# Norm sums two tiles wide and a rearranged norm chain in the FFN stage; attention's row-maximum units in another order

**Trace summary.** The page is one execution under the profiler, slowest core; times in us unless marked ns, Lnnn a source line. Parts: engine busy times, 40 slices in busy tenths (PEclk is TensorE's granted clock), DMA queues, the critical chain, the costliest instruction groups (busy, mean ns, idle before and its releaser), DMA issues. The chain is left out here.

```text
span 3565.6 us, 50576 instructions
## 1 busy us (share of the span) xinstructions
PE 3347.2 (94%) x18588; PEld 1944.4 (55%) x18588; DVE 2086.2 (59%) x4451; ACT 1651.5 (46%) x3086; POOL 2116.2 (59%) x1523
## 2 busy tenths in 40 slices
PE   6999997999999999999999999999999899969775
PEld 5888885544444444444444444444443688844332
DVE  3223225766666666666666666666663456645554
ACT  2111110565555655565565556556566112217653
POOL 2444342566676666766766766766677455524775
PEclk9999996999999999999999999999999899989887
DMA  4443435010110110110110110110200443422221
GB/s 150 132 140 118 136 108 154 25 49 25 49 49 25 49 49 25 49 49 26 49 49 25 52 45 25 58 40 25 58 19 19 144 146 130 137 110 80 95 95 71
DMA packets 157783, 256.60 MB, mean 72 GB/s; under 512 B 45824, under 2 KB 54272, under 8 KB 155744
## 3 DMA queue, kind: packets, MB, share of 16 engines
q1 hardware_dynamic: 145888, 215.61, 19.6%
q0 software_dynamic: 11648, 37.76, 3.2%
HBM read 153.70 MB, written 98.57 MB: 71 GB/s over the span
## 5 line engine op out<-in xcount | busy, mean ns | idle before, releaser
L579 ACT ACTIVATE probs<-ps_s 128x512 f32<-128x512 f32 (+3 forms) x2560 | 1211.8, 541 | 793.5 <-PE ps_s L729 685.7
L638 POOL TENSOR_TENSOR pairs<-probs 128x1024 f32<-128x1024 f32 (+2 forms) x640 | 1228.7, 1940 | 499.0 <-ACT probs L579 499.0
L665 DVE TENSOR_REDUCE part_max<-ps_m 128x1 f32<-128x512 f32 x1536 | 971.7, 684 | 345.5 <-PE ps_m L719 343.6
L729 PE MATMUL ps_s<-q_st,k_st 98*128 98x512 f32 (+3 forms) x2560 | 992.8, 400 | 7.9 <-ACT probs L579 6.2
L719 PE MATMUL ps_m<-k_st,q_st 96*128 96x512 f32 (+3 forms) x2560 | 958.8, 397 | 38.3 <-DMA ident<-identity 21.8
L729 PEld LDWEIGHTS ps_s<-q_st,k_st 98*128 98x128 f32 x2560 | 480.6, 189 | 562.0 <-ACT probs L579 264.4
L661 DVE CUSTOM_DVE_ANT_0 scratch<-ps_m,causal 128x128 f32<-128x128 f32 (+3 forms) x1024 | 463.5, 487 | 300.4 <-PE ps_m L719 292.1
L719 PEld LDWEIGHTS ps_m<-k_st,q_st 96*128 96x128 f32 x2560 | 489.6, 193 | 243.7 <-DVE part_max L665 130.7
L740 PE MATMUL ps_o<-probs,v_st 128*32 128x512 f32 (+3 forms) x5120 | 600.9, 541 | 0.5 <-POOL probs L622 0.5
L751 PE MATMUL ps_l<-pairs,ones 128*32 128x512 f32 (+1 forms) x2560 | 306.4, 550 | 0.9 <-POOL pairs L638 0.9
L251 DVE SCALAR_TENSOR_TENSOR prod<-ps_qk,bqk,trig 128x512 f32<-128x512 f32 x160 | 109.1, 745 | 294.4 <-POOL halves L217 161.9
(11 more groups left out here) (97 smaller groups left out, 3335.5 us busy)
## 6 DMA issues: line engine op xcount, KB each, us to landing
qk_halves<-halves SPq DMA_DIRECT2D x160, 256.0 KB
q_st<-qk_halves SPq DMA_DIRECT2D x64, 512.0 KB, 4.7
x_in<-x_chunks SPq DMA_DIRECT2D x8, 2048.0 KB, 12.0
q_st<-qk_halves SPq DMA_DIRECT2D x64, 256.0 KB, 3.4
att_o<-o_sb SPq DMA_DIRECT2D x64, 256.0 KB, 2.4
x<-z SPq DMA_DIRECT2D x32, 512.0 KB, 5.6
x<-x SPq DMA_DIRECT2D x32, 512.0 KB, 6.9
att<-att_o SPq DMA_DIRECT2D x7, 2048.0 KB, 8.3
```

Of the source, the lines that this page charges most:

```text
L579: act.activation(probs[:, x % RING, j, off:CH], ps_s[:, n % SB, off:CH], ACT.Exp, scale=HD ** -0.5).then_inc(exp_done, 1)
L638: pool.tensor_tensor(pairs[:, x // 2 % 2, heads, off:CH], probs[:, (x - 1) % RING, heads, off:CH], probs[:, x % RING, heads, off:CH], ALU. ...
L665: dve.tensor_reduce(part_max[:, j, t, g:g + 1], ps_m[:, bank, 0:w], AX.X, ALU.max).then_inc(m_used, 1)
L729: pe.matmul(ps_s[:, n % SB, off:CH], k_st[0:ROWS + 2, p % 2, kt * P:(kt + 1) * P], q_st[0:ROWS + 2, c, j, off:CH], start=True, stop=True). ...
```

**Timings so far.**

| | before |
|---|---|
| profiled execution, us | 3567.31 |
| its span, us | 3565.6 |
| mean granted TensorE clock | 0.966 |
| TensorE matmul busy | 3347.2 us, 94% |
| GpSimd busy | 2116.2 us, 59% |
| VectorE busy | 2086.2 us, 59% |
| ScalarE busy | 1651.5 us, 46% |
| 3280 to 3340 us (feed): TensorE / VectorE / ScalarE / GpSimd busy of 60 us | 51.11 / 41.00 / 41.38 / 40.24 |
| granted clock in 3220-3280, 3280-3340, 3340-3400 us | 0.97, 0.91, 0.83 |
| 560 to 2600 us (attend): TensorE's waits for VectorE's `part_max` | 5.9 us and 4.1 us |

**Computes.**

```python
scores = jnp.where(causal, einsum('bhqd,bhkd->bhqk', rope(q), rope(k)) / sqrt(32), -1e20)
out = softmax(scores) @ v
x = _layernorm(x + out @ w_o.T + b_o)
t = x.reshape(4096, 1024)[:, perm].reshape(4096, 16, 64)
t = gelu(einsum('bhd,hdm->bhm', t, up), approximate=False)      # up: 16 x 64 x 256
t = einsum('bhm,hmd->bhd', t, down).reshape(4096, 1024)[:, unperm]
x = _layernorm(x + t)        # (x - mean) / sqrt(var + 1e-5) over the 1024 channels
```

**Change tried.** The second norm (feed) sums two tiles at a time: its total is two tiles wide, three GpSimd adds in place of seven for each sum, and the sum over partitions takes two accumulating 512-column matmuls in place of one. The first norm (mix) keeps width 1. In the feed stage VectorE scales chunk c-2 wholly behind tile 0 (was tiles 0 and 1), centres chunk c-1 behind tiles 1 and 2 (was 2 and 3); ScalarE squares behind tiles 3 and 4 in pairs of pieces (was one behind each of tiles 3 to 6), and takes the root of chunk c-1 behind tile 7 of chunk c (was tile 0 of chunk c+1). The fourth split piece of a chunk is made in that chunk (upper behind tile 0, lower behind tile 3) and not in the one before. GpSimd no longer sums the first two tiles of z ahead of the scatter. At the end VectorE adds the last tile before it inverts and scales chunk 6. In the attend stage the units of one query tile go head by head, where they went key chunk by key chunk.

```diff
-MAXIMA = [... for t in range(c * TPC, (c + 1) * TPC) for g in range(c + 1) for j in range(GRP)]
+MAXIMA = [... for t in range(c * TPC, (c + 1) * TPC) for j in range(GRP) for g in range(c + 1)]
...
+        mine = src[:, part * self.width:(part + 1) * self.width, :]
-            pool.tensor_tensor(total, total, src[:, tile, :], ALU.add).then_inc(self.tallied[i], 1)
+            pool.tensor_tensor(total, total, mine, ALU.add).then_inc(self.tallied[i], 1)
...
-        pe.wait_ge(self.tallied[i], (n + 1) * (KT - 1))
-        pe.matmul(self.psum[:, i, :], self.ones, self.total[:, i, :], start=True, stop=True).then_inc(self.summed, 1)
+        pe.wait_ge(self.tallied[i], (n + 1) * self.adds)
+        for k in range(self.width):
+            ins = pe.matmul(self.psum[:, i, :], self.ones, self.total[:, i, k, :], start=(k == 0), stop=(k == self.width - 1))
+        ins.then_inc(self.summed, 1)
     def pe_squares(self, pe, n):
+        pe.wait_ge(self.scaled, n * (NPIECE + 1) + 1)
...
-        norm = Norm(nc, ctx, ones[:, :], 2, z_added, 2)
+        norm = Norm(nc, ctx, ones[:, :], 2, z_added, 2, PIECE)
...
# ScalarE
-            upper(0, range(NPIECE))
+            upper(0, range(NPIECE - 1))
-                    if c >= 2 and i == 0:
-                        norm.act_root(act, c - 2)
-                    if c + 1 < NCH and i in (2, 3, 6, 7):
-                        upper(c + 1, ((2, 3, 6, 7).index(i),))
-                    if c and 3 <= i < 7:
-                        norm.act_square(act, c - 1, behind, i - 3)
+                    if i == 0:
+                        upper(c, (NPIECE - 1,))
+                    if c + 1 < NCH and i in (2, 5, 6):
+                        upper(c + 1, ((2, 5, 6).index(i),))
+                    if c and i in (3, 4):
+                        norm.act_square(act, c - 1, behind, 2 * i - 6)
+                        norm.act_square(act, c - 1, behind, 2 * i - 5)
+                    if c and i == 7:
+                        norm.act_root(act, c - 1)
...
# GpSimd
-                    norm.pool_z(pool, c - 1, x[:, (c - 1) % XS, :, :], [KT - 1])
-                norm.pool_z(pool, c, x[:, c % XS, :, :], [1])
+                    norm.pool_z(pool, c - 1, x[:, (c - 1) % XS, :, :], [NPIECE - 1])
                 if c >= 2:
                     scatter(c - 2)
                 if c:
                     norm.pool_squares(pool, c - 1)
                 if c >= 2:
                     scattered_chunk(c - 2)
-                norm.pool_z(pool, c, x[:, c % XS, :, :], range(2, KT - 1))
+                norm.pool_z(pool, c, x[:, c % XS, :, :], range(1, NPIECE - 1))
...
# VectorE
-                    if c >= 2 and i < 2:
-                        scale(c - 2, (2 * i, 2 * i + 1))
-                    if c and i in (2, 3):
-                        norm.dve_centre(dve, c - 1, behind, (2 * i - 4, 2 * i - 3))
-                    if c + 1 < NCH and i in (4, 5):
+                    if c >= 2 and i == 0:
+                        scale(c - 2, range(NPIECE))
+                    if c and i in (1, 2):
+                        norm.dve_centre(dve, c - 1, behind, (2 * i - 2, 2 * i - 1))
+                    if i == 3:
+                        lower(c, (NPIECE - 1,))
+                    if c + 1 < NCH and i in (4, 5, 6):
                         lower(c + 1, (i - 4,))
-                if c + 1 < NCH:
-                    lower(c + 1, (2, 3))
+            add_tile(NCH - 1, KT - 1)
             norm.dve_invert(dve, NCH - 2)
-            scale(NCH - 2, range(NPIECE))
+            scale(NCH - 2, range(NPIECE // 2))
             behind = x[:, (NCH - 1) % XS, :, :]
-            add_tile(NCH - 1, KT - 1)
             norm.dve_centre(dve, NCH - 1, behind)
+            scale(NCH - 2, range(NPIECE // 2, NPIECE))
```

More of the change, by code:

```diff
@@ L314 @@
 SUM_LAG = 4
-MAXIMA = [(j, t, g) for c in range(CPB) for t in range(c * TPC, (c + 1) * TPC) for g in range(c + 1) for j in range(GRP)]
+MAXIMA = [(j, t, g) for c in range(CPB) for t in range(c * TPC, (c + 1) * TPC) for j in range(GRP) for g in range(c + 1)]
 NMAX = len(MAXIMA)
@@ L792, with __init__ @@
 class Norm:
-    def __init__(self, nc, ctx, ones, number, added, ahead):
+    def __init__(self, nc, ctx, ones, number, added, ahead, width):
         def sem(name):
             return ctx.enter_context(nc.semaphore(f"{name}_{number}"))
-        self.ones, self.added, self.ahead = ones, added, ahead
+        self.ones, self.added, self.ahead, self.width = ones, added, ahead, width
+        self.adds = KT // width - 1
         self.squares = ctx.enter_context(nc.sbuf_tensor(f"norm_squares_{number}", [P, KT, CH], F32))
-        self.total = ctx.enter_context(nc.sbuf_tensor(f"norm_total_{number}", [P, 2, CH], F32))
+        self.total = ctx.enter_context(nc.sbuf_tensor(f"norm_total_{number}", [P, 2, width, CH], F32))
         self.root = ctx.enter_context(nc.sbuf_tensor(f"norm_root_{number}", [P, CH], F32))
@@ L819, in start_dve, with add, pool_z @@
         dve.sem_inc(self.scaled, 1)
[L821 to L825, removed]
+    def add(self, pool, n, i, part, src):
+        total = self.total[:, i, :, :]
+        before = n * self.adds + part - 1
+        mine = src[:, part * self.width:(part + 1) * self.width, :]
+        if part == 1:
             pool.wait_ge(self.summed, 2 * n + 1 + i)
-            pool.tensor_tensor(total, src[:, 0, :], src[:, 1, :], ALU.add).then_inc(self.tallied[i], 1)
+            pool.tensor_tensor(total, src[:, 0:self.width, :], mine, ALU.add).then_inc(self.tallied[i], 1)
         else:
             pool.wait_ge(self.tallied[i], before)
-            pool.tensor_tensor(total, total, src[:, tile, :], ALU.add).then_inc(self.tallied[i], 1)
[L832 to L835, removed]
+            pool.tensor_tensor(total, total, mine, ALU.add).then_inc(self.tallied[i], 1)
+    def pool_z(self, pool, n, z, parts):
+        for part in parts:
+            pool.wait_ge(self.added, n * KT + (part + 1) * self.width + self.ahead)
+            self.add(pool, n, 0, part, z)
     def pool_squares(self, pool, n):
-        for tile in range(1, KT):
-            pool.wait_ge(self.squared, n * NPIECE + tile // PIECE + 1)
-            self.add(pool, n, 1, tile, self.squares)
+        for part in range(1, self.adds + 1):
+            pool.wait_ge(self.squared, n * NPIECE + ((part + 1) * self.width - 1) // PIECE + 1)
+            self.add(pool, n, 1, part, self.squares)
     def pe(self, pe, n, i):
-        pe.wait_ge(self.tallied[i], (n + 1) * (KT - 1))
-        pe.matmul(self.psum[:, i, :], self.ones, self.total[:, i, :], start=True, stop=True).then_inc(self.summed, 1)
+        pe.wait_ge(self.tallied[i], (n + 1) * self.adds)
+        for k in range(self.width):
+            ins = pe.matmul(self.psum[:, i, :], self.ones, self.total[:, i, k, :], start=(k == 0), stop=(k == self.width - 1))
+        ins.then_inc(self.summed, 1)
     def pe_squares(self, pe, n):
+        pe.wait_ge(self.scaled, n * (NPIECE + 1) + 1)
         for tile in range(KT):
@@ L951, in mix @@
         passed = sem("passed3")
-        norm = Norm(nc, ctx, ones[:, :], 1, tile_used, 4)
+        norm = Norm(nc, ctx, ones[:, :], 1, tile_used, 4, 1)
         sums = sb("sums3", [P, CH], F32)[:, :]
@@ L1251, in _ @@
                         gelu(c, i, m)
-                    if c >= 2 and i == 0:
-                        norm.act_root(act, c - 2)
-                    if c + 1 < NCH and i in (2, 3, 6, 7):
-                        upper(c + 1, ((2, 3, 6, 7).index(i),))
-                    if c and 3 <= i < 7:
-                        norm.act_square(act, c - 1, behind, i - 3)
-            norm.act_root(act, NCH - 2)
+                    if i == 0:
[7 more added lines that the diff above has]
+                        norm.act_root(act, c - 1)
             for i in range(NPIECE):
@@ L1294, in _ @@
                     scattered_chunk(c - 2)
-                norm.pool_z(pool, c, x[:, c % XS, :, :], range(2, KT - 1))
-            norm.pool_z(pool, NCH - 1, x[:, (NCH - 1) % XS, :, :], [KT - 1])
+                norm.pool_z(pool, c, x[:, c % XS, :, :], range(1, NPIECE - 1))
+            norm.pool_z(pool, NCH - 1, x[:, (NCH - 1) % XS, :, :], [NPIECE - 1])
             for n in (NCH - 2, NCH - 1):
@@ L1317, in add_tile @@
                 dve.tensor_tensor(x[:, c % XS, i, :], ps_d[:, i % 2, :], x[:, c % XS, i, :], ALU.add).then_inc(z_added, 1)
-            lower(0, range(NPIECE))
             def scale(n, pieces):
@@ L1322, in scale @@
                     norm.dve_scale(dve, x[:, n % XS, :, :], piece)
+            lower(0, range(NPIECE - 1))
             for c in range(NCH):
@@ L1331, in _ @@
                     add_tile(c, i)
-                    if c >= 2 and i < 2:
-                        scale(c - 2, (2 * i, 2 * i + 1))
-                    if c and i in (2, 3):
-                        norm.dve_centre(dve, c - 1, behind, (2 * i - 4, 2 * i - 3))
-                    if c + 1 < NCH and i in (4, 5):
+                    if c >= 2 and i == 0:
```

(11 more changed lines are left out.)

**Effect.** The changed kernel takes 3486.6 us (median of 4 runs, 3486.0 to 3487.2); the kernel before 3563.82 us (3563.58 to 3565.33).

The account below looks back on a forecast made before the run. The prediction took a chain of waits to bound the feed stage: 6 x 7.4 = 44 us from six periods plus 2 to 3 from its start and end, attention unchanged, so 3563.6 - 47 = 3517 us, range 3501 to 3541.

Parts of the forecast that it names:

- The feed stage is bound by a chain of waits from one chunk to the next: Feed stage: a chain, not an engine, bounds steady chunks; TensorE's stand, 57.4 us before norm matmuls, nearly vanishes; period 33.5 us.
- the 7.4 it went on with: Feed stage: the gain per period in us that the prediction multiplied by six periods to get 44 us.
- 27.8 us of tiles: Feed stage, one period: eight tiles that wait for nothing, at 3.47 us each.
- 4.2 of norm matmuls: Feed stage, one period: norm matmuls in us, with 2.1 us more per chunk, 1.05 us more per sum.
- 1.5 of waiting for ScalarE: Feed stage, each period: ScalarE, with paired squares and the root's two table loads in one gap, holds TensorE some 1.5 us.
- the ring: Feed stage chain between chunks: TensorE waits for GpSimd, which issues eight scatters, then adds the squares; period 41.4 us before.
- The reason given for it: Feed stage: scales, scatters and centring begin one to two tiles earlier, scatters then running from about 9.6 to 20 us.
- Three wide adds in 7.5 us: GpSimd, feed stage: three adds per sum take 7.5 us with gaps, where seven took about 9.9; from 2.38 us per 1024-column add.
- The start and the end of the stage at 2 to 3 us: Feed stage outside the six periods: its start and end give 2 to 3 us more gain.
- Attention stays as it was, the new order is worth a few us either way: Attend stage: TensorE is busy throughout and waits only 10 us for the maxima, so the unit order matters little.
- The way to the other side: Feed stage: wide adds delay VectorE, scale and scatter start late, period grows to 42 us, kernel 3568 us; slower given 0.03.

**Why the prediction was wrong.**

It forecast 3517 us in 3501 to 3541; the time is 3486.6. The direction was right, and so was the mechanism forecast for the feed stage in the main; the gain was 77 us where 47 were forecast. Most of what was missing, 27 us, came from the attention stage, which was forecast to stay as it was.

**The feed stage is bound by a chain of waits from one chunk to the next, and the stand (idle wait) of TensorE nearly vanishes: right.** A period (from the squares matmul of one chunk to that of the next) of 33.5 us was forecast and 33.1 measured (41.4 before); TensorE's stand before the norm matmuls fell from 55.2 us to 5.5. The six periods gave 46.4 us where 44 were forecast. The forecast's own numbers give 41.4 - 33.5 = 7.9 us a period, 47 in all, and not the 7.4 it went on with. That the period came out so close is partly luck. It was added up as 27.8 us of tiles, 4.2 of norm matmuls and 1.5 of waiting for ScalarE. The norm matmuls take 3.9 us (1.98 + 1.91), no matmul of the steady chunks is listed as waiting for ScalarE, and a wait for VectorE of about 1 us, which wasn't forecast, stands in its place. The other way round the ring, 14.0 us to the first scatter, 10.0 of scatters and 9.1 of adds, comes to 33.1 us too.

**The reason given for it was half of it.** The prediction let scales, scatters and centring all begin one to two tiles earlier. The scatter came 6.0 us earlier, but the scales only 2.6. The other 3.4 us lay, in the kernel before, in one add on GpSimd: the sum of tiles 0 and 1 of the current chunk stood ahead of the scatter in program order, and waited for VectorE. With one-tile sums and that add behind the scatter the kernel took 3512.3 us, with it ahead 3535.0 us and a period of 41.7 us again, in spite of all other moves. The six periods take 243.9 us there and 244.4 in the kernel before. So the moves that the prediction named don't shorten them while that add stands ahead of the scatter; what moving the add would give without them was not run. The second half is the wide adds: with one-tile sums in their place the kernel is 25.7 us slower than the full change.

**Three wide adds in 7.5 us: too low, 9.1 measured.** (The 9.9 us set against it were for six adds; seven took 11.4.) One alone takes 2.38 us, as in attention, but two of the three took 3.2 us each, beside VectorE's subtractions for the low part. It cost little: TensorE was busy for 31.6 of 33.0 us all the same. The wait that TensorE did get each chunk was not the forecast 1.5 us for ScalarE but about 1.0 us for such a subtraction, which took up to 3.75 us beside wide adds and 1.22 us alone.

**The start and the end of the stage at 2 to 3 us: too low, 7.7 measured.** From the first load of x to the first squares matmul it was 5.0 us less, from that of chunk 6 to the end 2.7 us less.

**"Attention stays as it was, the new order is worth a few us either way": this step failed.** It was worth 27 us, nearly all that was missing: with the unit order alone put back the kernel took 3513.6 us, close to the forecast 3517. The step rested on TensorE being busy throughout and on 10 us of listed waits. But matmul ends are modelled in this profile, and TensorE's waits stood elsewhere: in the idle time of the weight loads ahead of the units' products. Before the change those had stood 141.1 us for VectorE's maxima between 660 and 2600 us, after it 125.9. VectorE takes 684 ns to reduce a full-width unit and 281 to 287 for a 128-column diagonal one. Key chunk by key chunk, all full-width units of a query tile came in a row, then its four diagonal ones; where full ones followed each other, VectorE ran late, the three PSUM banks between TensorE and VectorE were full and TensorE stood. Head by head, the diagonal ones lie between the full ones: one step of the 40 in a group went from 4.40 to 3.64 us with the same number of units, and that is half of what a group of steps gained (1.5 us). In the old order the same step also took 3.64 us once the full-width maxima were cut to half their columns. With those shorter maxima the stage got 57 to 74 us shorter with TensorE's work unchanged, and the two orders came within 8.5 us of each other (one run each). The cause of these last 8.5 us stays open. About half of the 27 us (14.3) is the new order with as many units in each step as before; the other half is the count that each step gets, since the dealing by cost cuts the new sequence at other places: with the old counts and the new order the kernel took 3499.3 us.

**The account of the measured outcome.** Unit order 27.0 us, wide adds 25.7, the add moved behind the scatter 22.7: together 75.4 of the 78.2 us between 3564.8 and 3486.6. The last two figures are taken one on top of the other, from the full change downwards, and would come out otherwise in another sequence. The remaining 2.8 us, all other moves, are not clear of noise, since the last kernel of this row ran from 3530.1 to 3539.1 us. In the traces the feed stage alone lasts 369.9 us before, 362.7 with the adds one tile wide and the add ahead of the scatter, 339.3 with only the adds one tile wide, and 315.8 after: 7.2 us for all other moves, 5.9 of them before the first squares matmul, then 23.4 for the add and 23.5 for the wide adds.

**The way to the other side** (wide adds hold up VectorE until the period grows to 42 us) was partly seen: VectorE's subtraction was stretched. It stayed at one wait of about 1 us per chunk. The Trainium skill, "SBUF — State Buffer", section "SBUF: two separate sides", says that a GpSimd instruction that reads SBUF and a VectorE instruction with two SBUF inputs take a shared port pair in turns, each for its whole instruction. The traces agree: the subtraction, with both inputs in SBUF, went from 1.22 us to as much as 3.75 beside an add, and the add from 2.39 to 3.20, while VectorE's adds with one input in PSUM kept their 0.69 us.

**What to carry to other kernels.**

A "busy" engine in a profile can hide waits: before calling a stage bound by TensorE, look at the idle time of its weight loads, and compare the consumer's time per item with the time of a step, not only with the mean. Where a fixed program order sends long and short items through a few buffers, interleave them, so that the slower consumer never gets a run of long ones. In a ring of engines in program order, look for the one instruction that waits for the youngest data ahead of work that is already due; here moving one such add was worth 22.7 us, about as much as having three wide adds in place of seven (25.7).

**What the runs showed of the hardware.**

Two adds in one on GpSimd are hardly cheaper by themselves, 2.38 us for 1024 columns and 1.27 for 512; the run of seven became 2.3 us shorter (11.4 to 9.1 us) chiefly because three wide adds are six tiles' worth of adding where it was seven, and by fewer gaps. A TensorE stand of 6 to 9 us was paid for twice: after it a block of eight down products took 2.48 to 3.57 us and not 1.87, and a 512-column norm matmul 2.07 us and not 1.05; without the stand the granted clock was 1.00, the 2.4 GHz level, throughout the period.
